# Gated cross-attention block on one core: the second half of a unit's scores moves into the next slot, and score products alternate with transposes

## The edit

The second half of the scores of unit g is taken out of slot g and done in slot g+1, after q of unit g+1. Its six passes alternate with the first six of the eight transposes of probabilities. The six passes of the first half alternate with the four transposes of x or z in the slots (units 1, 3, 5, 6, 7) that have such transposes there. On VectorE the second mask addition and the row maximum move with it, ahead of q_lo of the next slot. Nothing is changed on ScalarE and GpSimd.

```diff
-            def scores(b, u, half):
-                for tt in range(2):
-                    toks = slice((2 * half + tt) * P, (2 * half + tt + 1) * P)
-                    mm = three(ps[:, SCORE, tt * W2:(tt + 1) * W2],
-                               [(q_hi[:, toks], q_lo[:, toks], k_bd[:, 0, u, :], k_bd[:, 1, u, :])], True, True)
-                mm.then_inc(s_s_mm, 1)
+            def score_pass(u, half, i):
+
+                tt, n = i // 3, i % 3
+                toks = slice((2 * half + tt) * P, (2 * half + tt + 1) * P)
+                mm = pe.matmul(ps[:, SCORE, tt * W2:(tt + 1) * W2], (q_lo if n == 1 else q_hi)[:, toks],
+                               k_bd[:, 1 if n == 2 else 0, u, :], start=(n == 0), stop=(n == 2))
+                if i == 5:
+                    mm.then_inc(s_s_mm, 1)
+
+            def turn_prob(b, u, i):
+
+                e, t = i // TT, i % TT
+                mm = pe.transpose(ps[0:JN, turned_bank(b, u) + e, t * P:(t + 1) * P],
+                                  prob[:, u % 2, 2 * t + e, :], ident[:])
+                if t == TT - 1:
+                    mm.then_inc(s_pt_mm, 1)
...
+                late_s = sv and not last_unit(b, u, 1)
+                if late_s:
+                    when(pe, s_masked, 2 * g - 1)
                 if pv:
-
-                    when(pe, s_masked, 2 * g if cur else 2 * NU * B)
-                    if not cur and not last_unit(b, u, 2):
-                        when(pe, s_o_lo, g - 2)
+                    if last_unit(b, u, 2):
+                        when(pe, s_masked, 2 * NU * B)
+                    else:
+                        turn_banks_free(b, u)
                     when(pe, s_prob, g - 1)
-                    for e in range(2):
-                        for t in range(TT):
-                            mm = pe.transpose(ps[0:JN, turned_bank(b, u) + e, t * P:(t + 1) * P],
-                                              prob[:, u % 2, 2 * t + e, :], ident[:])
-                        mm.then_inc(s_pt_mm, 1)
+                for i in range(2 * TT):
+                    if late_s and i < 6:
+                        score_pass(su, 1, i)
+                    if pv:
+                        turn_prob(b, u, i)
...
-                    if u < 2 and not pv:
-                        when(pe, s_masked, 2 * g)
+                    when(pe, s_masked, 2 * g)
                     when(pe, s_q_lo, g + 1)
-                    for t in X_TURN_5.get(x_slot(b, u), []) if nxt else []:
-                        turn_x(b + 1, t, WORK)
+                    x_turned = X_TURN_5.get(x_slot(b, u), []) if nxt else []
+                    for t in x_turned:
+                        when(pe, s_xn, TT * (b + 1) + t + 1)
                     if prev and u >= 5:
-                        turn_z(b, u - 4, WORK)
-                    scores(b, u, 0)
+                        when(pe, s_zn, TT * (b - 1) + u - 3)
+                    for i in range(6):
+                        score_pass(u, 0, i)
+                        for t in x_turned if i < DC else []:
+                            turn_x_chunk(t, WORK, i)
+                        if prev and u >= 5 and i < DC:
+                            turn_z_chunk(b, u - 4, WORK, i)
                 if pv and not last_unit(b, u, 2):
                     weigh_values(b, u)
...
-                if cur:
-                    when(pe, s_masked, 2 * g + 1)
-                    scores(b, u, 1)
+                if last_unit(b, u, 0):
+                    pe.wait_ge(s_masked, 2 * g + 1)
+                    for i in range(6):
+                        score_pass(u, 1, i)
...
+            def unmask_rest(b, u):
+
+                unmask(b, u, 1)
+                when(dve, s_masked, 2 * (b * NU + u) + 2)
+                dve.tensor_reduce(s_top[:], prob[:, u % 2, :, :], AX.X, ALU.max).then_inc(s_top_ok, 1)
...
                 for t in X_STATS_A.get(x_slot(b, u), []) if nxt else []:
                     x_stats(b + 1, t)
+                if sv and not last_unit(b, u, 1):
+                    unmask_rest(b if u else b - 1, su)
                 if sv and not cur:
...
-                if cur:
-                    unmask(b, u, 1)
-                    when(dve, s_masked, 2 * g + 2)
-                    dve.tensor_reduce(s_top[:], prob[:, u % 2, :, :], AX.X, ALU.max).then_inc(s_top_ok, 1)
+                if last_unit(b, u, 0):
+                    unmask_rest(b, u)
```

More of the change, by code:

```diff
@@ L482, in three, with turn_x_chunk @@
                 return mm
+            def turn_x_chunk(t, bank, c):
+                mm = pe.transpose(ps[:, bank, c * P:(c + 1) * P], xin[:, t, c * P:(c + 1) * P], ident[:])
+                if c == DC - 1:
+                    mm.then_inc(s_xt_mm, 1)
             def turn_x(b, t, bank):
@@ L487, in turn_x @@
                 for c in range(DC):
-                    mm = pe.transpose(ps[:, bank, c * P:(c + 1) * P], xin[:, t, c * P:(c + 1) * P], ident[:])
-                mm.then_inc(s_xt_mm, 1)
+                    turn_x_chunk(t, bank, c)
             def keys(j, chunks_of_k):
@@ L528, in _, with turn_banks_free, turn_z_chunk @@
             pe.wait_ge(s_w_lo, W_O)
-            def scores(b, u, half):
-                for tt in range(2):
-                    toks = slice((2 * half + tt) * P, (2 * half + tt + 1) * P)
-                    mm = three(ps[:, SCORE, tt * W2:(tt + 1) * W2],
-                               [(q_hi[:, toks], q_lo[:, toks], k_bd[:, 0, u, :], k_bd[:, 1, u, :])], True, True)
-                mm.then_inc(s_s_mm, 1)
+            def score_pass(u, half, i):
[11 more added lines that the diff above has]
+                    mm.then_inc(s_pt_mm, 1)
+            def turn_banks_free(b, u):
+                g = b * NU + u
+                when(pe, s_o_lo, g - 2)
+                if isinstance(b, int) and b == 0:
+                    if x_slot(0, u - 1) in X_TURN_7:
+                        pe.wait_ge(s_xt_lo, TT + X_TURN_7[x_slot(0, u - 1)][0] + 1)
+                    return
+                if u == 0 and has(b)[1]:
+                    pe.wait_ge(s_x_bn, TT * (b + 1) + 1)
+                elif u == 0:
+                    pe.wait_ge(s_res, TT * (b - 1) - (len(LATE_FF) if b == B else 0))
+                if has(b)[1] and u - 1 in X_TURN_7:
+                    when(pe, s_xt_lo, TT * (b + 1) + X_TURN_7[u - 1][0] + 1)
+                if u == 5:
+                    when(pe, s_zt_lo, TT * (b - 1) + 1)
+                if u in (6, 7):
+                    when(pe, s_res, TT * (b - 1) + u - 5)
+            def turn_z_chunk(b, t, bank, c):
+                mm = pe.transpose(ps[:, bank, c * P:(c + 1) * P], zn[:, t % 2, c * P:(c + 1) * P], ident[:])
+                if c == DC - 1:
+                    mm.then_inc(s_zt_mm, 1)
             def turn_z(b, t, bank):
@@ L539, in turn_z @@
                 for c in range(DC):
-                    mm = pe.transpose(ps[:, bank, c * P:(c + 1) * P], zn[:, t % 2, c * P:(c + 1) * P], ident[:])
-                mm.then_inc(s_zt_mm, 1)
+                    turn_z_chunk(b, t, bank, c)
             def feed_forward(b, t, bank):
@@ L570, in slot @@
                 yv, yu = unit_back(b, u, 3)
+                sv, su = unit_back(b, u, 1)
                 if cur:
@@ L1011, in slot @@
                 g = b * NU + u
-                sv, _ = unit_back(b, u, 1)
+                sv, su = unit_back(b, u, 1)
                 pv, _ = unit_back(b, u, 2)
```

## The program it belongs to

```python
x = x + jnp.tanh(g_xattn[0]) * xattn(_layernorm(x), ctx, mask, g_norm, null_kv, Wq, Wkv, Wout, g_out)
x = x + jnp.tanh(g_ffn[0]) * ffn(_layernorm(x), W, b, logits, u)   # one of 8 experts, chosen by argmax

def xattn(x, context, mask, g_norm, null_kv, Wq, Wkv, Wout, g_out):
    q = layer_norm(x, g_norm) @ Wq
    k, v = jnp.split(context @ Wkv, 2, axis=-1)
    # to 16 heads; a null key and value are appended, so 78 keys for each head
    sim = jnp.einsum('bhid,bhjd->bhij', q * s, k * s)
    attn = jax.nn.softmax(jnp.where(full_mask, sim, max_neg), axis=-1)
    out = jnp.einsum('bhij,bhjd->bhid', attn, v).reshape(b, -1, INNER) @ Wout
    return layer_norm(out, g_out)
```

## The kernel as it stood

| what | value |
|---|---|
| time, median of 3 runs | 755.5 us (755.33 to 755.79) |
| span of the profiled execution | 754.3 us |
| TensorE busy | 734.3 us, 97% |
| VectorE busy | 542.8 us, 72% |
| ScalarE busy | 304.8 us, 40% |
| GpSimd busy | 269.2 us, 36% |
| share of TensorE in the chain that ended last | 92% |
| start to start of two passes of 512 columns, timeline | 0.23 us |
| start to start of two score passes (156 columns), timeline | 0.11 us |
| span of four transposes of zn or xin, starts, timeline | 0.43 us |

### Profiler output for the unedited kernel

The page is one execution under the profiler, slowest core; times in us unless marked ns, Lnnn a source line. Parts: engine busy times, 40 slices in busy tenths (PEclk is TensorE's granted clock), DMA queues, the critical chain, the costliest instruction groups (busy, mean ns, idle before and its releaser), DMA issues.

```text
span 754.3 us, 11667 instructions
## 1 busy us (share of the span) xinstructions
PE 734.3 (97%) x3946; PEld 581.0 (77%) x3946; DVE 542.8 (72%) x1022; ACT 304.8 (40%) x524; POOL 269.2 (36%) x247
## 2 busy tenths in 40 slices
PE   5899999999999999999999999999999999999996
PEld 5887777777877787777777787778777778778765
DVE  4856877886579765887479865888569865587565
ACT  5634444543235442544335432544335423434331
POOL 2102434354233432344233533344333432244313
PEclk9999999999999999999999999999999999999999
DMA  7772340200122002100012002020020001000102
GB/s 225 241 248 100 102 148 18 68 16 24 42 72 64 8 28 83 47 34 22 28 74 76 5 31 83 17 63 22 14 83 25 0 36 64 29 0 16 70 5 79
DMA packets 29247, 45.50 MB, mean 60 GB/s; under 512 B 10641, under 2 KB 10657, under 8 KB 29225
## 3 DMA queue, kind: packets, MB, share of 16 engines
q1 hardware_dynamic: 28933, 44.87, 17.8%
q0 software_dynamic: 288, 0.35, 0.2%
q10 hardware_dynamic: 4, 0.00, 0.0%
HBM read 31.77 MB, written 13.43 MB: 60 GB/s over the span
## 4 chain that ended last, share of the span: by engine, by line
PE 92%; DVE 3%; ACT 2%; DMA 1%; issue 1%; POOL 0%; SPq 0%; ACTq 0%; DVEq 0%
PE ps L479 25%; PE ps L481 24%; PE ps L480 24%; PE ps L562 8%; PE ps L596 7%; PE ps L488 2%; PE ps L540 2%; DMA stage<-in_L_xattn_Wkv 1%; DVE row L967 0%; DVE row L960 0%; DVE y_stat L1104 0%; POOL prob L1196 0%; ACT p_t L785 0%; DVE z_stat L972 0%; ACT o_hi L800 0%
## 5 line engine op out<-in xcount | busy, mean ns | idle before, releaser
L1196 POOL TENSOR_TENSOR prob<-prob,s_top 128x624 f32<-128x624 f32 x63 | 93.3, 1481 | 295.7 <-DVE s_top L1094 295.7
L1205 POOL TENSOR_TENSOR prob<-prob,s_rcp 128x624 f32<-128x624 f32 x63 | 82.8, 1314 | 126.6 <-DVE s_rcp L1042 126.6
L770 ACT ACTIVATE q_hi<-ps 128x512 fp32r<-128x512 f32 x64 | 38.1, 596 | 164.2 <-PE ps L481 164.2
L479 PE MATMUL ps<-wo_hi,o_hi 128*128 128x512 f32 x252 | 104.3, 414 | 0.0
L479 PE MATMUL ps<-xt_hi,wq_hi 128*128 (+1 forms) x256 | 103.0, 402 | 0.0
L481 PE MATMUL ps<-xt_lo,wq_hi 128*128 (+1 forms) x256 | 100.5, 392 | 0.0
L480 PE MATMUL ps<-xt_hi,wq_lo 128*128 (+1 forms) x256 | 100.0, 390 | 0.0
L481 PE MATMUL ps<-wo_lo,o_hi 128*128 128x512 f32 x252 | 99.5, 395 | 0.0
L480 PE MATMUL ps<-wo_hi,o_lo 128*128 128x512 f32 x252 | 99.5, 395 | 0.0
L1005 DVE TENSOR_TENSOR prob<-ps,mask_bias 128x312 f32<-128x312 f32 x128 | 61.1, 477 | 38.0 <-PE ps L481 37.7
L1081 DVE TENSOR_TENSOR o_lo<-ps,o_hi 128x512 fp32r<-128x512 f32 x63 | 43.5, 690 | 42.6 <-ACT o_hi L800 42.6
(11 more groups left out here) (129 smaller groups left out, 1508.1 us busy)
## 6 DMA issues: line engine op xcount, KB each, us to landing
xin<-in_x SPq DMA_DIRECT2D x32, 256.0 KB, 3.1
x_res<-in_x SPq DMA_DIRECT2D x8, 1024.0 KB, 5.1
out<-row SPq DMA_DIRECT2D x30, 256.0 KB, 2.0
stage<-in_L_xattn_Wkv SPq DMA_DIRECT2D x6, 512.0 KB, 6.5
k_dram<-k_st SPq DMA_DIRECT2D x8, 308.0 KB, 4.6
k_raw<-k_dram SPq DMA_DIRECT2D x16, 154.0 KB, 2.7
v_sb<-v_dram SPq DMA_DIRECT2D x16, 154.0 KB
stage<-in_L_xattn_Wq SPq DMA_DIRECT2D x4, 512.0 KB, 4.8
```

Of the source, the lines that this page charges most:

```text
L479: pe.matmul(out_ap, a_hi, b_hi, start=(first and n == 0), stop=False)
L770: act.activation(q_hi[:], ps[:, WORK, :], ACT.Copy).then_inc(s_q_hi, 1)
L1196: pool.tensor_tensor(prob[:, i, :, :], prob[:, i, :, :], spread(s_top[:]), ALU.subtract)\
L1205: pool.tensor_tensor(prob[:, i, :, :], prob[:, i, :, :], spread(s_rcp[:]), ALU.mult)\
```

## A guess before measuring

The prediction took TensorE, 97% busy, to bound the kernel. A new p_t wait of 59 us less 15 us saved by alternating made it 44 us slower, 799.5 us; it predicted 799 us, range 776 to 815.

## On the chip

The kernel now needs 10.7% more time.

The changed kernel takes 837.75 us, the median of 4 runs (835.33 to 839.46), beside 755.64 us for the kernel before (755.33 to 758.48): a ratio of 1.1073, 95% interval 1.1042 to 1.1104. It is 82 us slower.

The account below looks back on a forecast made before the run.

Parts of the forecast that it names:

- TensorE bounds the kernel and hardly waits: Whole kernel: TensorE 97% busy with hardly a wait, so a slot costs the sum of its passes.
- The move opens a wait on p_t of 59 us: TensorE ahead of the product with the values: waits 1.1 us in three slots, 0.7 in five, plus new keys; 59 us.
- Net: 59 - 15: Whole kernel: 59 us of wait less 15 us saved, 44 us slower, 799.5 us; slower by over 0.2% given 0.83.
- Alternating saves 15 us, since a score pass's weight load hides beside a transpose with its narrower load: Six pairs of score pass and probability transpose: about 0.04 us each, 0.25 us a slot, 15 us over 62 slots.
- With x or z nothing was expected: Score passes alternating with transposes of x or z on TensorE: no saving, as their loads are full width.
- The saving was counted in full: In the net sum, the whole 15 us from alternating on TensorE was taken off the 59 us of waits.

## Afterwards

### Why the prediction was right in its direction and wrong in its size

The main cause of the 82 us: with the second half of the scores done after the next q, the row maximum and thus the exponential come 3 us later in the slot, and ScalarE and VectorE, which work in program order, hold back what stands behind their wait for the exponential: on ScalarE p_t, the transposed probabilities that the product with the values needs; on VectorE xin, the normalised x that TensorE transposes, and xt_lo, the low part of the transposed x, which must be out of its bank before the next q is written there. TensorE then waits 72.7 us more and its clock falls at times. With p_t moved ahead of the exponential and the sum moved behind xt_lo, and the scores left in their new place, the kernel took 767.8 us instead of 837.8; the same two moves on the kernel before took 756.8 us, no difference to its 755.5.

- **TensorE bounds the kernel and hardly waits.** Right: 20 us idle in 754.3.
- **The move opens a wait on p_t of 59 us.** Right in mechanism and nearly in size. The wait measured 50.7 us over 63 slots. In a slot with x transposes the chain from the last score pass to the end of p_t took 4.74 us (363.21 to 367.95) where 4.9 to 5.1 were forecast, since the subtraction took 1.23 us in place of up to 1.48; the wait was 0.40 us for a forecast 0.7. In the slots where new keys stand between the exponential and p_t it was 1.75 us (forecast 1.9) and 1.35 us (forecast 1.5). With p_t ahead of the exponential this wait fell to 0.9 us.
- **Net: 59 - 15.** This is the step that failed. The sum had one wait in it and left out two terms. The first is VectorE: its sum waits for the same late exponential, and in two slots of a batch xin or xt_lo, which TensorE waits for, stand behind it: 15.9 us on xt_lo and 4.5 us on xin. With the sum moved behind xt_lo alone these fell to 3.0 us and none, and the kernel took 823.1 us. The second is the clock: the mean granted clock fell from 0.997 to 0.971. Lost clock went from 2 to 24 us, so it cost up to 22 us; TensorE's busy time, 9.5 us up although alternating takes 10.9 us off, gives about 20 us. No run separates the clock from the waits that go with it; with p_t moved ahead of the exponential and the sum behind xt_lo, and so with most of the new waits gone, it was back at 0.993.
- **Alternating saves 15 us, since a score pass's weight load hides beside a transpose with its narrower load.** The saving is there, the size was over: with the waits mostly gone it took 10.9 us off TensorE's busy time. Pairs of a score pass and a transpose of probabilities start 0.185 us apart (410.22, 410.41, 410.59 in the changed kernel), where apart they take 0.11 each, 0.22 a pair. With x or z nothing was expected, as their loads are full width, yet these pairs start 0.20 us apart (414.33, 414.53, 414.73), a little less than 0.22. And in the kernel before, the transposes of probabilities, with loads of 78 columns, start 0.11 us apart (eight of them: last start 0.76 us after the first), as those of x do, with loads of 128 (four: 0.32 us). So that a load hides is likely, and that the narrower load makes the difference is not shown. The Trainium skill, "TensorE: Matmul & The Clock Gate", section "LDWEIGHTS (loading the stationary operand)", puts a load's time by its columns, by its formula an estimated 107 ns for 128 and 65 for 78. The 0.11 us between score passes, longer than the estimated 0.07 us of streaming, agrees with the first; the equal distances of the two kinds of transposes do not show the second.
- **The saving was counted in full.** In the changed kernel it was worth less than nothing: with the second half as one block, not alternating, it took 816.7 us, 21 us less, and the p_t wait fell from 50.7 to 23.4 us. Alternating puts the last score pass 0.85 us behind the first (362.36 to 363.21), the block 0.52 us, and the chain from that pass sets the slot. Only with both orders mended did it pay, 3.7 us (771.5 to 767.8).

The sum with the missing terms, in spans: idle +72.7 (p_t +49.3, xt_lo +15.9, xin +4.5, q_lo +3.9, the rest -0.9), alternation -10.9, clock about +20.4 as the remainder, together +82.2.

That ScalarE, VectorE and GpSimd work strictly in order, so that nothing passes a waiting instruction, is stated in the Trainium skill, "Perfetto Trace Analysis", section "Tensor Engine Instruction (MATMUL, LD_WEIGHTS)"; the trace agrees: ScalarE sat idle for 2.01 us ahead of the exponential with p_t's input ready.

What stays open: the 12 us between the changed kernel with both moves of order (767.8) and the kernel before. The waits left name xt_lo and q_lo, but no run took those away. Two things in the kernels bear on them, and no run tests either. Before, the second half of the scores ran between the product with the values and the next q (413.47 to 414.20), which gave xt_lo 0.7 us more to leave its bank. And in the changed kernel the waits of the probability transposes for their banks come ahead of the late score passes too: with both moves of order 4.6 us of waits on xt_lo fall there.

### What to carry to other kernels

Before work is moved to a later place in a pipeline, follow its last product through every engine that waits for it, and list on each of them what stands behind that wait in program order: that is what becomes late, not only the product's own consumer. Where something ready stands behind the wait, move it ahead; here two such moves were worth 70 us and nothing where the wait was short. Then order the passes of the bounding engine by what the longest chain needs first, and only then for overlap of loads with streams.

### What the runs showed of the hardware

The clock fell although, after the head of the program, TensorE never stood still for more than 2.9 us at a time. Ahead of the fall to 0.50 at 371 us in the changed kernel it had waited 1.75, 0.40 and 2.28 us in two slots. Between 200 and 650 us it fell so five times there (at 251, 275, 371, 467 and 563 us), each time for about 3.5 us; the fall at 251 us came with waits of 0.83, 0.36, 0.62 and 0.33 us in two slots. With the sum moved behind xt_lo, where p_t alone was waited for in these slots, it fell at 407 us after waits of 0.38 and 1.34 us. In the kernel before and with both moves of order the mean was 0.997 and 0.993.

The subtraction of the maximum on GpSimd took 1481 ns on average in the kernel before and 1.23 us in all 63 slots of the changed one, the same instruction on the same data. The timeline of the kernel before shows that it goes by what VectorE does beside it. It took 1.23 us in 30 slots, with nothing or mostly the statistics of a normalisation beside it; 1.46 us in 13, beside the normalisation of xin (TENSOR_SCALAR); 1.74 us in 14, beside two SCALAR_TENSOR_TENSOR on row; and 2.14 to 2.21 us in 6, beside the low part of a weight. One of the 14:

```profile
339.88 1.74 POOL L1196 TENSOR_TENSOR prob<-prob,s_top 128x624 f32<-128x624 f32 x1 [2.29 <-DVE s_top L1094]
```

```profile
340.64 1.52 DVE L967 SCALAR_TENSOR_TENSOR row<-row,y_rstd,x_res 128x512 f32<-128x512 f32 x1
```

In the changed kernel q_lo is what runs beside it in every slot. So the move also made this step of the chain shorter, by 0.25 us on average.
